# Two mixture-of-experts layers on one core: the end of the first stage reordered, with two banks for its last tiles, one-hot rows built by groups, shared sums added by DMA, and four more weight pieces loaded ahead

### What is the reference?

```python
# x (4,512,512), fside (4,512,512), cond (4,128); everything float32
for layer in (0, 1):
    # conditioning: bidirectional decayed scan over fside, r = x, k = v = fside
    ek = exp(min(k, 30)); a_t = a_{t-1} * decay + ek_t * v_t; b_t = b_{t-1} * decay + ek_t
    nf, df = scan(forward); nb, db = scan(reverse)
    euk = exp(min(u + k, 30))
    h = sigmoid(r) * (nf + nb - ek*v + euk*v) / max(df + db - ek + euk, 1e-8) * (0.8 + 0.2*tf)
    if layer == 0:   # 8 experts, top 2, inner width 256, plus one shared expert
        ht = rmsnorm(h); probs = softmax(ht @ router_w); topv, topi = top_k(probs, 2)
        out = sum_k topv_k/sum(topv) * down(silu(ht@gate_e) * (ht@up_e)) + shared(ht)
    else:            # 32 experts, top 6, inner width 352, capacity 512, plus a shared expert of 704
        ...
    x = x + out
```

### Which lines change?

- The steps 16 to 18 of the loop and the first steps of the following one are written out as one list: tiles 10 and 11 are gated at step 15, 12 to 15 right after; their transposes alternate between two PSUM banks and two rooms in SBUF.
- One-hot rows: the position inside a slot group is taken per group of four tiles (`places0`), without the experts' offset; the block number is filled for all 32 at once in `table0`, followed by 32 matmuls in a row.
- Shared blocks of layer 0 no longer load x into the output buffer and add it on VectorE. Eight DMAs copy x to `Y0` in DRAM; ScalarE scales the block out of PSUM, and a GpSimd-issued DMA adds it to `Y0`.
- Weight pieces 15 to 18 are loaded straight into parts of `Whi`/`Wlo` not yet in use, at steps 8 to 11; the two staging buffers carry the others.
- The low halves of pieces 14, 15, 17, 19, 21, 23 and 25 move from VectorE to GpSimd.
- The first scan unit of layer 1 is done, up to its backward scans, inside the new list.

```diff
-            out.append((0, e, c * 1024, 1024, e * 3072 + c * 1024, "pool" if 3 <= len(out) < 14 else "dve"))
+            out.append((0, e, c * 1024, 1024, e * 3072 + c * 1024, "pool" if 3 <= len(out) < 15 or len(out) % 2 else "dve"))
...
+AHEAD = (15, 16, 17, 18)
+RING = [k for k in range(len(PIECES)) if k not in AHEAD]
...
-    return min(i + 5, 17)
+    return min(i + 5, 15) if i < 12 else 16
...
+            k = RING[done["load"]] if done["load"] < len(RING) else len(PIECES)
+            if k < upto and done["load"] < sum(j < done["lo"] for j in RING) + 2:
+                yield "w_load", k
...
-            if done["hi"] < done["load"]:
+            if done["hi"] in AHEAD or done["hi"] in RING[:done["load"]]:
...
+        if 8 <= s < 12:
+            yield "w_load", AHEAD[s - 8]
...
+        if 3 <= s < 11:
+            yield "first", s - 3
...
+    for i in (10, 11):
+        yield "f_turn", i
+        yield "logit", i
+    yield "k_turn", 15
+    yield "f_hi", 10
+    yield "f_tanh", 14
+    yield "f_tanh", 15
+    yield "f_lo", 10
+    yield "row", 10
+    yield "x_turn", 10
+    for i in range(12, NT):
+        yield "gate", i
+    yield "f_turn", 12
+    yield "f_sq", 12
+    yield "f_turn", 13
+    yield "f_sq", 13
+    yield from weights(1, 27)
+    yield "f_hi", 11
+    yield "r_top", 2
+    yield "r_red", 2
+    yield "f_var", 12
+    yield "f_var", 13
+    yield "r_pos", 2
+    yield "r_copy", 2
+    yield "f_lo", 11
+    yield "row", 11
+    yield "x_turn", 11
+    yield "f_sq", 14
+    yield "f_sq", 15
+    yield "f_var", 14
+    yield "f_var", 15
+    yield "logit", 12
+    yield "f_turn", 14
+    yield "r_wts", 2
+    yield from weights(1, 27)
+    yield "logit", 13
+    yield "f_turn", 15
+    yield "places0", 0
+    yield "logit", 14
+    yield from weights(1, 27)
+    yield "gu_pe", 9
+    yield "places0", 1
+    yield "logit", 15
+    yield "gu", 9
     yield "r_top", 3
     yield "r_red", 3
-    yield "gu_pe", 12
+    yield "h_turn", 8
+    for i in (12, 13):
+        yield "f_hi", i
+        yield "f_lo", i
+        yield "row", i
+        yield "x_turn", i
+    yield from weights(1, 27)
     yield "r_pos", 3
+    yield "r_copy", 3
+    yield "down", 7
+    yield "r_count", 0
     yield "r_wts", 3
-    yield from loads(2, 27)
+    yield "gu_pe", 10
+    yield "places0", 2
+    yield from weights(1, 27)
+    yield "gu", 10
+    yield "h_turn", 9
+    yield "places0", 3
+    yield "down", 8
+    yield from weights(1, 27)
+    yield "gu_pe", 11
     yield "table0", 0
     for j in range(3):
         yield "gather", R0 + j
-    for j in range(-4, NB0 + 2):
+    for i in (14, 15):
+        yield "f_hi", i
+        yield "f_lo", i
+        yield "row", i
+        yield "x_turn", i
+    half[0] = 33
+    yield "gu", 11
+    yield from weights(1, 27)
+    yield "h_turn", 10
+    yield "down", 9
+    yield "k_fwd", 16
+    yield from weights(1, 27)
+    for n in range(12, R0):
+        yield "gu_pe", n
+        yield "gu", n
+        yield "h_turn", n - 1
+        yield "down", n - 2
+        yield from weights(1, 27)
+        if n == 13:
+            yield "k_bwd", 16
+            yield from after_half()
+    yield from weights(2, 27)
...
+        A0 = RT[0][:, :, :].rearrange("p q c -> p (q c)").bitcast(F16).rearrange("p (n c) -> p n c", n=32)
+        B0 = RT[1][:, 0:2, :].rearrange("p q c -> p (q c)").bitcast(F16)[:, 0:32 * NB0].rearrange("p (n j) -> p n j", n=32)
+        AB = [pair(W[:, 26112:27136]) for W in (Whi, Wlo)]
...
+        def staged(k):
+
+            l, e, c0, cw, at, who = PIECES[k]
+            if k in AHEAD:
+                m = AHEAD.index(k)
+                to = 18432 + 3072 * (m // 2)
+                return (Whi, Wlo)[m % 2][:, to:to + 2 * cw].bitcast(F32), d_ahead, 16 * (m + 1)
+            m = RING.index(k)
+            return ST[m % 2][:, 0:cw], d_w[m % 2], 16 * (m // 2 + 1)
...
+        def f_bank(f):
+            return psG[0][1] if f < 13 or f == 14 else psX
+
+        def f_room(f):
+
+            return OT[:, 0:512] if f in (13, 15) else HT32[:, :]
...
+            def first(g):
+
+                S.dma_start(Y0[g * 256:g * 256 + 256, :], xtok[g * 256:g * 256 + 256, :]).then_inc(d_first, 16)
...
-            def x2_load(o):
-
-                if o >= 4:
-                    landed(eng, o - 4)
-                S.dma_start(OB[o % 4][:, :], xtok[o * P:o * P + P, :]).then_inc(d_x2[o % 4], 16)
...
+                if what == "shared" and l == 0:
+                    eng.wait_ge(b_out0, n + 1)
+                    eng.wait_ge(d_first, 16 * (j // 2 + 1))
+                    G.dma_start(Y0[j * P:j * P + P, :], OB[o % 4][:, :], accum_op=ALU.add).then_inc(d_add[o % 4], 16)
...
-                A.copy(HT32[:, :], f_bank[tile(f)[0]][:, :]).then_inc(f_ht, 1)
+                    eng.wait_ge(f_lgm, f - 1 if 13 <= f < NT else f)
+                A.copy(f_room(f), f_bank(f)[:, :]).then_inc(f_ht, 1)
...
+                if what == "shared":
+                    A.activation(OB[o % 4][:, :], psO[bank(o)][:, :], ACT.Copy, scale=UN).then_inc(b_out0, 1)
+                    return
...
+            def places0(b):
+
+                ks = slice(8 * b, 8 * b + 8)
+                pv = posb[:, b * 32:b * 32 + 32].rearrange("p (i e) -> p i e", i=4)
+                o = OH[:, b * 64:b * 64 + 64].rearrange("p (i k e) -> p i k e", i=4, k=2)
+                pr = OT[:, 512:576].rearrange("p (i k e) -> p i k e", i=4, k=2)
+                eng.wait_ge(r_posr, b + 1)
+                after(V.tensor_tensor(pr, o, bc(pv.unsqueeze(2), [P, 4, 2, 8]), ALU.mult))
+                after(V.tensor_reduce(gq[:, ks].rearrange("p (i k) -> p i k", i=4), pr, AX_X, ALU.add))
+                split_slot(ks)
+                if b == 3:
+
+                    x_there(eng, 11)
+                    eng.wait_ge(d_row[5], 16 * rows_stored(11))
+                for n in range(8 * b, 8 * b + 8):
+                    V.tensor_scalar(A0[:, n, :], iota16[:, :], qa[:, n:n + 1], tid[:, n // 2:n // 2 + 1],
+                                    ALU.is_equal, ALU.mult)
...
-                after(V.tensor_scalar(cn[:, 2, :], cn[:, 2, :], 128.0, None, ALU.mult))
-                pv = posb[:, :].rearrange("p (i e) -> p i e", i=16)
-                ov = OH[:, 0:256].rearrange("p (i k e) -> p i k e", i=16, k=2)
-                eng.wait_ge(r_posr, 4)
-                after(V.tensor_tensor(pv, pv, bc(cn[:, 2:3, :], [P, 16, 8]), ALU.add))
-                after(V.tensor_tensor(ov, ov, bc(pv.unsqueeze(2), [P, 16, 2, 8]), ALU.mult))
-                ks = slice(0, 32)
-                after(V.tensor_reduce(gq[:, ks].rearrange("p (i k) -> p i k", i=16), ov, AX_X, ALU.add))
-                split_slot(ks)
-                after(V.tensor_copy(ja[:, ks], gj[:, ks]))
-                for h in range(8):
-                    hots(0, h)
+                ov = OH[:, 0:256].rearrange("p (n e) -> p n e", e=8)
+                pr = OT[:, 512:768].rearrange("p (n e) -> p n e", e=8)
+                after(V.tensor_tensor(pr, ov, bc(cn[:, 2:3, :], [P, 32, 8]), ALU.mult))
+                after(V.tensor_reduce(ja[:, :].unsqueeze(2), pr, AX_X, ALU.add))
+                after(V.tensor_tensor(ja[:, :], ja[:, :], gj[:, :], ALU.add))
+
+                for z in (12, 13):
+                    x_there(eng, z)
+                    eng.wait_ge(d_row[z % 6], 16 * rows_stored(z))
+                V.tensor_tensor(B0, bc(iota16[:, 0:NB0].unsqueeze(1), [P, 32, NB0]),
+                                bc(ja[:, :].unsqueeze(2), [P, 32, NB0]), ALU.is_equal).then_inc(r_hot, 1)
+                after(V.scalar_tensor_tensor(out=gq[:, :], in0=ja[:, :], scalar=128.0, in1=qa[:, :], op0=ALU.mult,
+                                             op1=ALU.add))
                 after(V.tensor_tensor(le[:, :, :], bc(cn[:, 1:2, :], [P, 39, 8]),
                                       bc(iota[:, 0:39].unsqueeze(2), [P, 39, 8]), ALU.is_le))
                 after(V.tensor_reduce(ebf[:, :].unsqueeze(2), le[:, :, :], AX_X, ALU.add))
                 after(V.tensor_scalar(ebf[:, :], ebf[:, :], 7.0, None, ALU.min))
                 V.tensor_copy(ebi[:, :], ebf[:, :]).then_inc(r_exp, 1)
                 V.tensor_copy(sl0[:, :], gq[:, :]).then_inc(r_sl, 1)
-                eng.wait_ge(r_tab, 8)
+                eng.wait_ge(r_tab, 1)
                 rows(0, psl[:, 0:NB0], idt[:, 0:NB0])
...
-                    eng.wait_ge(d_x2[o % 4], 16 * OUT[o][1])
-                    before = OB[o % 4]
...
+                    eng.wait_ge(f_ht, f - 1 if 13 <= f < NT else f)
...
+            def r_count(_):
+                logits_free()
+                eng.wait_ge(r_red, 4)
+                M.matmul(l_bank[0][:, 0:8], ones16[:, :], macc[4][:, 0:8], start=True, stop=True).then_inc(r_cnt, 1)

             def table0(_):
                 logits_free()
-                M.matmul(l_bank[0][:, 0:8], ones16[:, :], macc[4][:, 0:8], start=True, stop=True).then_inc(r_cnt, 1)
-                eng.wait_ge(r_cni, 1)
```

(153 more changed lines are left out.)

52 lines of the change are left out of this document (23 added, 29 removed).

### What did one profiled run look like?

How to read it: one execution, slowest core, us unless ns; L and a number is a source line. 1 busy time by engine, 2 the same in 40 slices (tenths; PEclk the granted TensorE clock), 3 DMA queues, 4 the chain that set the end, 5 groups by cost and what they waited for, 6 DMA issues and landing times.

```text
span 1637.6 us, 23557 instructions
## 1 busy us (share of the span) xinstructions
PE 1349.4 (82%) x8165; PEld 808.3 (49%) x8165; DVE 1040.1 (64%) x1852; ACT 710.2 (43%) x1183; POOL 575.1 (35%) x442
## 2 busy tenths in 40 slices
PE   0055665678888178898989999999999999999998
PEld 0023333233444045565655566666666666666664
DVE  8999986799999447777745444444444444444222
ACT  3365552244444353332225544454444454544332
POOL 1343330233332352331113444444444444444433
PEclk9987776799999579998999999999999999999999
DMA  3444464568775596763127898898988889989664
GB/s 99 138 133 122 144 192 123 160 164 183 194 169 129 171 240 157 151 148 105 41 82 201 211 202 196 207 206 192 208 206 204 208 198 194 221 200 188 110 116 72
DMA packets 227282, 269.38 MB, mean 164 GB/s; under 512 B 149792, under 2 KB 149920, under 8 KB 227168
## 3 DMA queue, kind: packets, MB, share of 16 engines
q1 hardware_dynamic: 192816, 180.04, 42.6%
q0 software_dynamic: 34352, 87.84, 26.4%
HBM read 167.87 MB, written 66.13 MB: 143 GB/s over the span
## 4 chain that ended last, share of the span: by engine, by line
PE 52%; DVE 32%; DMA 7%; issue 5%; ACT 3%; POOL 1%; SPq 0%; POOLq 0%; DVEq 0%; ACTq 0%
PE psG L1548 28%; PE psO L1577 17%; DVE wkFD L1131 7%; DMA ST<-W 4%; PE psH L1557 3%; DMA XSp<-XG 2%; DVE wkFD L1109 2%; DVE wkFN L1102 2%; DVE wkFD L1098 2%; PE psX L1509 2%; DVE wkEU L1122 1%; DVE wkFD L1119 1%; DVE wkFN L1138 1%; DVE HS L1381 1%; DVE wkFN L1112 1%
## 5 line engine op out<-in xcount | busy, mean ns | idle before, releaser
L1548 PE MATMUL psG<-Whi,XSp 128*128 128x352 f16 (+2 forms) x3000 | 669.6, 329 | 4.2 <-issue 1.7
L1577 PE MATMUL psO<-Whi,HS 128*128 128x512 f16 (+1 forms) x1180 | 402.8, 394 | 0.0
L1548 PEld LDWEIGHTS psG<-Whi,XSp 128*128 128x128 f16 x3000 | 295.2, 99 | 207.2 <-issue 30.4
L1548 PE MATMUL psG<-Wlo,XSp 128*128 128x352 f16 (+2 forms) x1500 | 387.9, 328 | 0.0
L855 POOL DMA_INDIRECT out<-OB,posb x128 | 201.6, 1575 | 415.2 <-ACT OB L1035 411.0
L1354 DVE SCALAR_TENSOR_TENSOR Wlo<-ST,Whi 128x1088 f16<-128x1088 f32 (+1 forms) x122 | 157.1, 1289 | 242.3 <-ACT Whi L996 242.3
L1373 DVE SCALAR_TENSOR_TENSOR H<-H,psG 128x352 f32<-128x352 f32 (+1 forms) x215 | 105.3, 490 | 220.8 <-ACT H L1015 220.8
L1577 PE MATMUL psO<-Wlo,HS 128*128 128x512 f16 (+1 forms) x590 | 232.7, 394 | 0.0
L1015 ACT ACTIVATE H<-psG 128x352 f32<-128x352 f32 (+1 forms) x215 | 95.4, 444 | 247.6 <-PE psG L1548 247.6
L1548 PEld LDWEIGHTS psG<-Wlo,XSp 128*128 128x128 f16 x1500 | 149.2, 99 | 94.0 <-issue 8.5
L1577 PEld LDWEIGHTS psO<-Whi,HS 128*128 128x128 f16 x1180 | 119.1, 101 | 123.2 <-issue 16.2
(11 more groups left out here) (190 smaller groups left out, 1363.3 us busy)
## 6 DMA issues: line engine op xcount, KB each, us to landing
ST<-W SPq DMA_DIRECT2D x136, 544.0 KB, 5.2
ST<-W SPq DMA_DIRECT2D x27, 512.0 KB, 4.6
slots<-OB SPq DMA_DIRECT2D x39, 256.0 KB, 2.2
wkK<-fT SPq DMA_DIRECT2D x32, 256.0 KB, 3.5
xrows<-XG SPq DMA_DIRECT2D x20, 256.0 KB, 4.4
OB<-x SPq DMA_DIRECT2D x16, 256.0 KB, 3.9
y0rows<-OB SPq DMA_DIRECT2D x16, 256.0 KB, 2.2
out<-OB SPq DMA_DIRECT2D x16, 256.0 KB, 3.1
```

The costliest lines, as they stand in the source:

```text
L1548: op = M.matmul(o, hx[:, x, q * P:q * P + P], w(half_, off + c, nn), start=first, stop=last)
L1577: op = M.matmul(psO[bank(o)][:, :], HS[a][:, x, q * P:q * P + P], columns[n](half_, off0 + q * 512, 512), start=(q == 0 and x == 0 and hal ...
```

### How long did it take before?

| | before |
|---|---|
| median of 3 runs | 1637.16 us (1631.82 to 1639.45) |
| the profiled execution, its own time | 1639.41 us |
| its span in the profile | 1637.6 us |
| PE / VectorE / ScalarE / GpSimd busy | 82% / 64% / 43% / 35% |
| mean granted TensorE clock | 0.934 |
| DMA queues: hardware, software | 42.6%, 26.4% of 16 engines' span |

### What happened to the run time?

Run time went down by 0.58%.

| | before | after |
|---|---|---|
| median | 1638.29 us (20 runs) | 1627.74 us (20 runs) |
| ratio after / before | | 0.9942, 95% interval 0.9932 to 0.9952 |
| profiled execution, its own time | 1639.41 us | 1625.65 us |
| its span in the profile | 1637.6 us | 1623.8 us |
| mean granted TensorE clock | 0.934 | 0.939 |

The kernel became faster by 10.6 us, 0.6%. The two profiled executions lie 13.8 us apart, 3 us more than the medians, so sums from the traces are good to a few us.

The account below looks back on a forecast made before the run. No engine was taken as the limit before the first routed block, where waits in turn fill the time; the scan loop and routed stage were bound by VectorE. Stretch -25 and loop about -4 sum to about -28 us: 1609 us, range 1592 to 1630.

Parts of the forecast that it names:

- The loop: Scan loop of layer 0, bound by VectorE: seven additions and one low half go, about -4 us, less a gate brought forward.
- The work of VectorE in the stretch behind it: Between layer 0's last scan unit and the first routed block, VectorE's work was to shrink from 72.9 to near 60 us.
- the fills of one-hot rows: Eight pairs of one-hot rows, 11.2 us, become 32 single fills, about 6.4 us, and one wide fill, some 1.5.
- 76 to 80 us instead of 103: Stretch from layer 0's last scan unit to the first routed block, with VectorE and PE work interleaved: -25 us.
- 7.2 us as a wait on the load of a piece: After the table, the last weight pieces come through two staging buffers, with a 7.2 us wait on the load itself.
- The rival that was named: GpSimd's low halves, doubled ScalarE pass and adding DMAs in line before the first routed block: 45 us lost, about 1650; slower 0.06.
- done beside the routing rather than behind it: Weight pieces before the first routed block run beside the routing, part of the stretch's -25 us.
- The routed stage: Behind the stretch, bound by VectorE, 198 of 207 us, with the same 31 half units, so the shift carries to the end.

### Why was the prediction wrong: right direction, gain mis-sized?

The forecast was 1609 us (1592 to 1630), the kernel took 1627.7 us against 1638.3: the direction was right and the time inside the range, but the gain was 10.6 us where 28 were forecast.

**What caused the measured gain.** The scan loop of layer 0 ends 4.1 us earlier and the row indices for the routed blocks are ready 14.5 us earlier; 4.4 us of this are lost again before the first routed block, and the shift of about 10 us is then carried to the end. Of the 14.5 us, 10.4 were gained between the loop's end and the row indices: there VectorE's work fell from 48.7 to 44.2 us, and its idle time from 21.1 to 15.2. The largest single change in that idle time is at the logits, where VectorE's waits fell from 18.0 to 8.4 us while some others grew. No run takes these parts of the gain apart.

**The loop: right in size.** It was said that seven additions and one low half leave VectorE's loop, for 4 us. The last reciprocal ended at 219.5 us instead of 223.6. Six additions and one low half left, and VectorE's work up to that mark fell from 214.5 to 211.1 us.

**The work of VectorE in the stretch behind it: too low.** Some 12 us less were forecast (72.9 to near 60), 8.0 less were measured (74.0 to 66.0). The mis-sized term is the fills of one-hot rows, put at 6.4 us in all. They took 11.3: two groups of eight at 1.9 us and two at 3.8 us. The slow groups are those beside which GpSimd makes a low half of a weight piece; with those low halves given back to VectorE all four groups took 1.87 us. The timeline of the changed kernel, first of VectorE:

```profile
247.18 3.76 DVE L1444 TENSOR_SCALAR RT<-iota,qa,C 128x128 f16<-128x128 f16 x8
...
252.31 1.87 DVE L1444 TENSOR_SCALAR RT<-iota,qa,C 128x128 f16<-128x128 f16 x8
...
264.16 3.77 DVE L1444 TENSOR_SCALAR RT<-iota,qa,C 128x128 f16<-128x128 f16 x8
```

then of GpSimd:

```profile
248.74 2.15 POOL L922 TENSOR_TENSOR Wlo<-Whi 128x1024 f16<-128x1024 f32 x1 [4.41 <-ACT Whi L1119]
...
264.42 2.11 POOL L922 TENSOR_TENSOR Wlo<-ST,Whi 128x1024 f16<-128x1024 f32 x1 [1.19 <-ACT Whi L1119]
```

**The step that failed: "76 to 80 us instead of 103", that is, waits that overlap.** With 60 us of work for VectorE that sum left it 16 to 20 us of idle time once the work was interleaved. From the last reciprocal to block 16 the stretch took 98.5 us against 104.5, and VectorE idled 32.4 us of it, against 30.5 before. One wait was exchanged for another: the logits gave 9.6 us, and behind the table VectorE stood still for 10.9 us at once. The reason for this standstill is the order in GpSimd's queue. The change put the rows of tiles 14 and 15 behind the table and moved low halves of weight pieces to GpSimd; three gathers waited there, first for the row indices and from 278.8 to 286.7 us for those rows, and a low half whose input was ready at 273.5 us started at 290.5. Only then could the next weight piece be loaded. With the gathers issued two blocks later and nothing else changed the idle fell to 3.3 us and the kernel took 1622.3 us; with the rows of those two tiles stored before the table it took 1622.5 us. So 4 to 5 of the missing 17 us are this queue, shown in two ways. With the gathers later, VectorE's idle time in the stretch fell by 8.3 us, but its work grew by 2.3 us, 1.9 of them in one short instruction that now ran beside a low half on GpSimd.

The forecast also read 7.2 us as a wait on the load of a piece. That is the time of the load itself; in the kernel before, ScalarE stood still 2.9 us for it, and VectorE 3.0 us for ScalarE.

**The rival that was named: partly true.** It was said that GpSimd's low halves in line before the first routed block could cost more than all was worth. One of them stood in line behind the gathers, and that order cost 4 to 5 us, not 45. With the odd pieces' low halves back on VectorE the kernel took 1625.2 us, and the first sum of layer 1 came 5 us earlier in its trace. What the doubled pass of ScalarE and the adding DMAs cost was not measured.

**The pieces loaded ahead: no measurable gain.** With pieces 15 to 18 sent through the two staging buffers the kernel took 1628.2 us, within noise of 1627.7, and in its trace block 16 is 3.7 us later. The forecast took it as given that the weight pieces are "done beside the routing rather than behind it"; the last low half starts at 309.7 us, against 311.0 before, although the table is ready 14.5 us earlier.

**PE's amount of work does not set the stretch in the changed kernel.** With a third of the products of eight shared blocks left out PE was busy 9 us less in the stretch (56.8 us instead of 65.8), the first routed block came at the same time and the kernel took 1625.8 us. Whether it would once the gathers no longer stand in the way is open.

**What stays open.** Of the 17 us missing the queue explains 4 to 5. The fills may be another 5; that was read from their durations and not isolated by a run in which only they change. The rest is further idle time in turn, 8.4 us at the logits among it, that I had assumed away. No run took it apart.

**The routed stage: right.** It was taken as bound by VectorE, carrying the shift to the end. In the first 212.1 us from block 16 on, VectorE is busy 202.0. From block 16 to the first sum of layer 1 it took 235.4 us before and 232.6 after, and from there to the end 1074.2 and 1073.3.

### What carries over to other kernels?

Idle time in a stretch with no full engine is not by itself a reserve that interleaving frees; go through each engine's queue in order and ask what its next instruction waits for, and what of the critical stream stands behind it. An instruction that waits for a late result (here a gather on the table and on two stores) should not be queued ahead of work that feeds a ring of buffers. When work moves to an engine "with room", look at its place in that queue, and at what the other engine runs beside it, before its duration.

### What did the runs show of the hardware?

Eight fp16 fills of 128 x 128 on VectorE take 1.87 us alone and 3.76 us when a GpSimd subtraction of 2.1 us runs beside them; the difference, 1.9 us, is close to the length of the GpSimd instruction, which reads as one waiting for the other rather than both going slower. With the gathers later, a VectorE instruction of 0.17 us, started beside such a subtraction, took 2.09. A split of a tile that takes 0.74 us alone took 2.10 us in the same neighbourhood, at 240.3 us, beside a GpSimd low half from 239.7 to 241.8. The Trainium skill, "SBUF — State Buffer", section "SBUF: two separate sides", calls the port pair that VectorE and GpSimd share an "exclusive lock", "not a bandwidth split", held for a whole instruction; the traces here agree, with 3.76 against 1.87 us.

With some of PE's work left out, its granted clock was lower: in the stretch behind the table, with the gathers later, it was 0.90 (between the levels of 1.2 and 2.4 GHz, mostly the upper), and with a third of the products left out as well 0.70. PE was busy 24.2 us for 100 matmuls and 22.3 us for 74, and nothing was gained. Each figure is of one execution, and that the missing work caused the lower clock is not shown.
